# Constant products in TensorE's waits of a state-space stage, and statistics moved behind a norm in the feed-forward stage

**Trace summary.** The page is one execution under the profiler, slowest core; times in us unless marked ns, Lnnn a source line. Parts: engine busy times, 40 slices in busy tenths (PEclk is TensorE's granted clock), DMA queues, the critical chain, the costliest instruction groups (busy, mean ns, idle before and its releaser), DMA issues.

```text
span 1449.1 us, 28033 instructions
## 1 busy us (share of the span) xinstructions
PE 1364.8 (94%) x9814; PEld 1339.2 (92%) x9814; DVE 798.8 (55%) x2016; ACT 696.4 (48%) x1539; POOL 429.6 (30%) x406
## 2 busy tenths in 40 slices
PE   8999998999967888889999999999999999999997
PEld 8999997998867887889999999999999999999997
DVE  5678886687856667644534435435435435435432
ACT  4555555777745444534434435434434434434432
POOL 1467764111100267783111111111121121122111
PEclk9999998999987667899999999999999999999999
DMA  8960003000001123244321221321222212210100
GB/s 277 248 120 0 0 0 117 1 0 0 0 3 31 44 64 88 53 133 105 89 70 22 85 71 22 88 62 25 92 50 72 79 27 80 60 26 7 11 10 10
DMA packets 89390, 84.90 MB, mean 59 GB/s; under 512 B 39876, under 2 KB 80256, under 8 KB 89072
## 3 DMA queue, kind: packets, MB, share of 16 engines
q1 hardware_dynamic: 44496, 70.08, 15.8%
q0 software_dynamic: 44544, 13.22, 6.3%
q10 hardware_dynamic: 288, 0.79, 0.2%
HBM read 56.84 MB, written 32.56 MB: 62 GB/s over the span
## 4 chain that ended last, share of the span: by engine, by line
PE 58%; DVE 1%; issue 1%; ACT 0%; POOLq 0%; DVEq 0%
PE S L559 7%; PE S L560 7%; PE S L561 7%; PE O L905 7%; PE O L907 6%; PE O L906 6%; PE R L559 6%; PE R L561 6%; PE R L560 6%; PE X L829 1%; DVE hm L1587 0%; DVE mlo L1581 0%; POOLq L91 0%; PE X L773 0%; ACT L1160 0%
## 5 line engine op out<-in xcount | busy, mean ns | idle before, releaser
L1705 POOL DMA_INDIRECT out_h<-ys,tix x72 | 152.2, 2114 | 641.1 <-ACT ys L1150 400.9
L1587 DVE TENSOR_TENSOR hm<-gl,S 128x374 f32<-128x374 f32 (+1 forms) x144 | 78.3, 544 | 335.1 <-ACT gl L1160 335.1
L905 PE MATMUL O<-wohi,mhi 128*124 128x256 f32 (+3 forms) x792 | 226.5, 286 | 3.7 <-DVE wolo L1530 3.1
L906 PE MATMUL O<-wolo,mhi 128*124 128x256 f32 (+3 forms) x792 | 223.8, 283 | 0.0
L907 PE MATMUL O<-wohi,mlo 128*124 128x256 f32 (+3 forms) x792 | 223.7, 282 | 0.0
L559 PE MATMUL S<-gxhi,whi 128*128 128x374 f32 (+3 forms) x576 | 193.0, 335 | 6.1 <-issue 4.9
L561 PE MATMUL S<-gxhi,wlo 128*128 128x374 f32 (+3 forms) x576 | 192.7, 335 | 0.0
L560 PE MATMUL S<-gxlo,whi 128*128 128x374 f32 (+3 forms) x576 | 192.7, 335 | 0.0
L559 PE MATMUL R<-gxhi,whi 128*128 128x374 f32 (+1 forms) x480 | 160.6, 335 | 0.0
L561 PE MATMUL R<-gxhi,wlo 128*128 128x374 f32 (+1 forms) x480 | 160.4, 334 | 0.0
L560 PE MATMUL R<-gxlo,whi 128*128 128x374 f32 (+1 forms) x480 | 160.4, 334 | 0.0
(11 more groups left out here) (255 smaller groups left out, 3381.7 us busy)
## 6 DMA issues: line engine op xcount, KB each, us to landing
wst<-in_w SPq DMA_DIRECT2D x16, 1368.0 KB, 8.9
wost<-in_wo SPq DMA_DIRECT2D x8, 1280.0 KB
xrows<-wst SPq DMA_DIRECT2D x1, 9275.0 KB, 52.4
pst<-in_patches SPq DMA_DIRECT2D x7, 864.0 KB, 6.2
out_h<-h SPq DMA_DIRECT2D x16, 276.0 KB
gr<-xrows SPq DMA_DIRECT2D x16, 258.8 KB
gr<-xrows SPq DMA_DIRECT2D x24, 128.4 KB
gr<-xrows SPq DMA_DIRECT2D x8, 256.7 KB
```

The lines of the kernel that those rows point to most:

```text
L905: nc.tensor.matmul(o, lh, wohi[0:hn, i, :], start=i == 0, stop=False)
L906: nc.tensor.matmul(o, lh, wolo[0:hn, i, :], start=False, stop=False)
L1587: nc.vector.tensor_tensor(hm[i % 2][0:hn, 0:n], gl[i % 2][0:hn, 0:n], banks((S, R)[i % 2], n, hn)[:, 1, :], ALU.mult).then_inc(s["hm_done" ...
L1705: pool.indirect_dma_start(out=out, out_offset=bass.IndirectOffsetOnAxis(tix[j][0:a, t:t + 1], 0), in_=ys[t][0:a, :], in_offset=None, bound ...
```

**Starting point.**

| | before |
|---|---|
| time, median of 3 runs | 1445.99 us (1445.57 to 1450.5) |
| profiled execution: time, span | 1450.93 us, 1449.1 us |
| mean granted TensorE clock over the span | 0.951 |
| TensorE busy, whole span | 1364.8 us (94%) |
| VectorE busy, ScalarE busy, whole span | 798.8 us (55%), 696.4 us (48%) |
| feed-forward stage, 330 to 360 us: TensorE busy, VectorE busy, clock | 27.98, 24.30 of 30 us, 1.00 |
| state-space stage, 510 to 520 us: TensorE busy, VectorE busy, clock | 8.75, 6.89 of 10 us, 0.66 |
| one chunk of the state-space stage (first product of `state_out`, 516.08 to 526.20 us) | 10.12 us |
| one block of `state_stats` (L1313, three per chunk) | 0.41 us |

**Reference program.**

```python
def _L0_ffn_ref(x, W1, b1, W2, b2):            # second layer
    Wq1, Wq2 = _quantize(W1), _quantize(W2)
    h = jax.nn.relu(jnp.einsum('bsd,fd->bsf', x, Wq1) + b1)
    return jnp.einsum('bsf,df->bsd', h, Wq2) + b2

def _reference_tuple_inner(x, B_w, C_w, log_A, D_param):   # third layer
    A = jnp.exp(log_A)
    x_proj = jnp.einsum('bld,nd->bln', x, B_w)
    def step(h, u):
        h = A * h + u
        return (h, h)
    _, hs = jax.lax.scan(step, h0, jnp.swapaxes(x_proj, 0, 1))
    y = jnp.einsum('lbn,dn->bld', hs, C_w) + x * D_param
    ...
h = jnp.concatenate([_L0_tok_ref(...), txt], axis=1)
h = h + _L0_attn_ref(_layernorm(h), ...)
h = h + _L0_ffn_ref(_layernorm(h), ...)
h = h + _L1_attn_ref(_layernorm(h), ...)
h = h + _L1_ffn_ref(_layernorm(h), ...)        # 8 experts, each token goes to 2
```

**Change tried.** In every chunk of the state-space stage TensorE does further products of two constants, 128x128 by 128x256, whose results nothing reads: six into bank R ahead of the wait for the router's rows (chunks after the fourth), six into bank S after the scan of the chunk has read it. The wait for the router's rows moves behind the first six. In the feed-forward stage VectorE does the norm and the split of block 6 ahead of `state_stats`, and `state_moments` and `state_keep` after the split of block 7.

```diff
+        STEADY_R, STEADY_S = 6, 6
...
+            def keep_streaming(bank, n):
+
+                for _ in range(n):
+                    nc.tensor.matmul(bank[:, 0:D], bhi[:, 0, :], chi[:], start=True, stop=True)
+
+            def router_transpose(c, dst=R, stream=0):
+
-            def router_transpose(c, dst=R):
-
-                pe.wait_ge(s["rows_done"], c + 1)
                 if not (fixed(c) and c == 0):
                     pe.wait_ge(s["rx_done"], c)
+                keep_streaming(dst, stream)
+                pe.wait_ge(s["rows_done"], c + 1)
...
                 if live(c, 3):
-                    router_transpose(c - 3)
+                    router_transpose(c - 3, R, STEADY_R if c > 3 else 0)
+                pe.wait_ge(s["s_scan"], c + 1)
+                keep_streaming(S, STEADY_S)
...
                 split(5)
+                ln_norm(dve, n + 2, ahead(c + 2))
+                split(6)
                 if not (fixed(c) and c < 2):
                     state_stats(c - 2)
-                ln_norm(dve, n + 2, ahead(c + 2))
+                split(7)
                 if not (fixed(c) and c < 2):
                     state_moments(c - 2)
-                split(6)
-                if not (fixed(c) and c < 2):
                     state_keep(c - 2)
-                split(7)
```

**Predicted.** It took TensorE, at a mean clock of 0.66, with ScalarE's chain to bound the state-space stage, and TensorE the feed-forward stage. The sum was 1446 - 18 - 7, about 1421 us, range 1400 to 1449 us.

**After the run.** Faster: a run takes 1.6% less time than it did.

The changed kernel took 1424.22 us (median of 4, 1420.95 to 1425.56) against 1445.78 us for the kernel before: a ratio of 0.9841, 95% interval 0.9813 to 0.9868. In a later comparison on one chip it took 1419.62 us against 1451.3 us, a ratio of 0.9784 (0.976 to 0.9808). The profiled span went from 1449.1 to 1419.1 us.

A forecast was written before the change was run, and what follows sets the result against it.

The forecast's parts named there:

- state-space term: State-space stage: constant products in TensorE's waits hold the clock up; 24 us over 16 chunks counted, 18 us taken as likeliest.
- price of 1.5 us a chunk: State-space stage: of some 2.2 us saved per 10.1 us chunk, 1.5 us counted because VectorE is already 6.95 us busy.
- discount for the clock: State-space stage: the clock is not expected to be held everywhere, so 18 us is taken instead of 24 us.
- VectorE as the next limit: State-space stage: VectorE, busy 6.95 us of 10 us in dependent steps, limits the gain to 1.5 us a chunk.
- The feed-forward term: Feed-forward stage: three blocks of 0.41 us moved behind the norm cover TensorE's wait, 8.9 us over 13 chunks; 7 us gained.
- The case on the other side: State-space stage: clock doesn't respond, products lose 14 us, feed-forward gain partly eaten; near 1455 us; slower by over 0.5%: 0.14.
- The experts held up by GpSimd: Experts' start: GpSimd, 7.87 us busy in 10 us, sends rows at its own pace; perhaps 1435 us, no separate chance.

**Why the prediction was right.**

I forecast 1421 us from 1446, with 18 us from the state-space stage and 7 us from the feed-forward stage. Measured were 1424.2 us against 1445.8 and, in a later comparison, 1419.6 against 1451.3.

**The main cause is TensorE's granted clock in the state-space stage.** Over eleven steady chunks it was 0.67 before, a mixture of the two levels, and a chunk took 10.3 us; with the constant products it is 0.94, and a chunk takes 8.5 us (VectorE's scans that bound these chunks began at 454.16 and 567.24 us before, at 442.62 and 536.00 after). From the first scan to the experts' first product the stage went from 161.3 to 141.5 us. With the same products cut from 256 columns to 8, in the same places and behind the same waits, the clock fell back to 0.69 over these chunks, the stage took 170.0 us, and the kernel 1448.8 us, a ratio of 0.9999 to the kernel before. The rest of the program did not move: from the experts' first product to the end took 865.0 us before and 864.4 after.

The Trainium skill ("TensorE: Matmul & The Clock Gate", section "Part 1: The HAM clock gate") says of the clock gate that the throttled state is the default and that activity releases it, and its table has two states, 1.2 and 2.4 GHz. The trace agrees: a tile of the output product takes 1.56 us in one stretch and 0.84 to 0.85 us in another, and what TensorE does in its waits decides which of the two prevails (0.94 with products of 256 columns there, 0.69 with products of 8).

**How large the state-space term was.** I had reckoned that at the upper level a chunk could be 2.2 us shorter, that VectorE would let 1.5 us of that through, 24 us over 16 chunks, and that the clock would not be held everywhere, and took 18 us. Measured were 19.7 us for the stage: the eleven steady chunks bring 19.7 us, 1.8 us each, the chunks ahead of them another 1.9, and 1.9 are given back at the stage's end. So the price of 1.5 us a chunk was too low, the discount for the clock came on top of it, and the loss at the end wasn't in the sum; that 18 lies so near 19.7 is in part luck. Two smaller terms were off as well. I let two tiles of the output product save 0.7 us each, but the second took 1.28 us already before and could save 0.44. And I put six of the constant products at 0.7 us at the upper level and at 1.3 us at the lower; they took about 0.8 us (504.64 to 505.44 us) and 1.43 us (506.26 to 507.69 us).

The clock falls in some of the chunks still. In one of them (501 to 510 us of the changed kernel's trace) TensorE counts the routed tokens, waits 0.54 us for VectorE and does the router's small products; the six constant products behind these still run at the upper level, and then the transposes go from 0.69 to 1.11 us.

At the stage's end, from the last scan to the experts' first product, it is 18.7 us instead of 16.9. In the last chunk the constant products run at the lower level ahead of the last output product, and VectorE waits for that product before its last sums, which the experts' first product waits for in turn:

```profile
540.96 1.63 PE L760 MATMUL S<-chi,bhi 128*128 128x256 f32 x6
542.39 0.41 PE L750 MATMUL O<-chi,shi 128*92 128x256 f32 x1
```

```profile
545.47 0.95 DVE L1444 TENSOR_TENSOR h<-h,O 92x768 f32<-92x768 f32 x1 [2.09 <-PE O L754]
```

Before, VectorE had no wait at that sum, which began 7.8 us after the last scan; now it begins 9.5 us after it. With only the six products ahead of the input's transposes the end took 17.9 us. No run left the products out of the last chunk alone, so that the 1.9 us would come back is not shown.

**VectorE as the next limit**, at 1.5 us a chunk, is not borne out. Two chunks in a row at a clock of 1.00 took 7.76 and 8.82 us (scans at 451.07, 458.83 and 467.65 us), 2.0 us less on average than a chunk before. Over the eleven steady chunks of the changed kernel TensorE is idle for only 6.9 of 93.4 us, 4.0 of them in waits for ScalarE's router rows and 2.2 for VectorE; before it was 17.3 of 113.1. What would bound the stage if the clock were held throughout was not tried.

**The feed-forward term** was right in mechanism and size: I had counted 7 us for TensorE's wait for the norm, 8.9 us over 13 chunks, without saying what became of the rest. With the new order alone, and no constant products, that wait is 0.0, a steady chunk of the stage goes from 10.3 to 9.7 us, and the kernel took 1441.3 us against 1448.0, 6.7 us less. The VectorE work that was moved lands in time that VectorE spent waiting for ScalarE: its waits for the hidden blocks go from 23.2 to 12.2 us (270 to 410 us of the traces).

**The case on the other side** (the clock doesn't respond, and the products only cost time) had 1455 us. Its mechanism exists: with products of 8 columns the clock hardly responded (0.69 over the eleven steady chunks, 0.67 before), and the stage was 8.8 us longer than with the new feed-forward order alone, where I had put 14 us for the wide ones. Of these 8.8 us 3.0 came up to the last scan, 0.2 us a chunk where I had put 0.9, and 5.8 at the stage's end, which I had not thought of. That took away all that the order had gained.

**The experts held up by GpSimd**, which I had at 1435 us, did not come about: their first product began 29.4 us earlier (554.74 instead of 584.11 us), and the time from there to the end didn't grow (865.0 before, 864.4 after).

**What to carry to other kernels.**

Where the granted clock of a stage lies between the two levels, look at the short waits of TensorE and at the small products around them, not only for the microseconds of waiting: here wide products of constants, put into waits of 1.41 and 0.38 us in a chunk of 10.1 us, brought 1.8 us a chunk by the clock. It isn't enough that the waits are filled: products of 8 columns in the same places left the clock at 0.69 and cost time. In the last chunk, whose result the next stage waits for, the filling seems to cost more than it brings: 1.9 us were lost there, though no run tried that by itself. When two parts of a change act in separate stages, run each alone and beside the whole on one chip: medians of a few executions (ratios of 0.9841 and 0.9843) hid some 7 us.

**What the runs showed that I had not expected.**

TensorE's busy share does not tell its clock: with products of 8 columns it was busy 20.71 of 22 us at a clock of 0.66, with products of 256 columns 20.18 of 22 us at 0.94. And six products of 8 columns are hardly cheaper than six of 256: one group took 0.98 us, begun at the upper level and ended at the lower, and one 1.42 us at the lower, against 0.96 us at the upper level and 1.63 us at the lower.

The clock at the start of the feed-forward stage (0.79 to 0.91 in the eight traces, though none of these kernels changes the code ahead of it) goes with 3.6 us of that stage's length (168.2 us at 0.79, 164.6 at 0.90, with the same order), about half of what the new order brings.
